# Two rings of gathered rows, index copies on VectorE, and longer lags between the steps of a graph network

## The edit

The rows get two rings of 17 columns in all stages but s2. Indices have eight buffers, and VectorE copies them, ahead of its other steps; it also clears the rings. GpSimd only waits for the indices and gathers. A step that another engine feeds runs with a lag of one group more than that step. The default unrolling is eight. In g1 and s1 some banks are doubled, and in s1 the transposes of own rows are a step of their own.

```diff
-def over_groups(eng, stages, unroll=4):
+def over_groups(eng, stages, unroll=8):
...
+            self.rings = 1 if split else 2
+            self.rows = ph.tile("rows", [P, self.rings * K, width])
...
-            self.index = ph.pair("index", [P, BATCHMAX], U32, n=4)
+            self.index = ph.pair("index", [P, BATCHMAX], U32, n=2 * SG)
...
+        def ring(self, q):
+
+            return K * (q.e // SG) if self.rings == 2 else 0
+
+        def clear(self, dve):
+
+            for n in range(self.rings):
+                dve.memset(self.rows[:, n * K:(n + 1) * K, :], 0.0).then_inc(self.cleared, 1)
+
+        def aim(self, dve, q):
+
+            if not is_first(q.t, self.rings * SG):
+                if self.halves:
+                    dve.wait_ge(self.ready, q.t - 3)
+                else:
+                    dve.wait_ge(self.summed, q.t - (7 if q.r == SG - 1 else 6))
             a, b = self.batch(q)
-            pool.tensor_copy(self.index[q.r][:, 0:b - a], col(idx, q.m * K + a, b - a)).then_inc(self.indexed, 1)
+            dve.tensor_copy(self.index[q.e][:, 0:b - a], col(idx, q.m * K + a, b - a)).then_inc(self.indexed, 1)
...
-            if is_first(q.t, SG):
-                pool.wait_ge(self.cleared, q.t + 1)
-            else:
-                wait_for(pool, self.summed, self.freed(q))
+            if is_first(q.t, self.rings * SG):
+                pool.wait_ge(self.cleared, q.t // SG + 1)
             wait_for(pool, self.indexed, q.t + 1)
...
-            over_groups(pool, [(0, lambda q: self.aim(pool, q)), (1, lambda q: self.gather(pool, q))])
+            over_groups(pool, [(0, lambda q: self.gather(pool, q))])
...
+        def on_vector(self, dve, stages):
+
+
+            self.clear(dve)
+            over_groups(dve, [(0, lambda q: self.aim(dve, q))] +
+                        [((3 if self.halves else 4) + lag, stage) for lag, stage in stages])
...
-                over_groups(pe, [(1, sums), (2, dense)])
+                over_groups(pe, [(1, flip), (2, sums), (4, dense)])
...
-                over_groups(pe, [(4, gates), (3, sums)], XS)
+                over_groups(pe, [(5, gates), (3, sums)], XS)
...
-                over_groups(act, [(1, open_), (2, weigh), (4, gate), (4, candidate), (3, hold)], XS)
+                over_groups(act, [(4, hold), (6, candidate), (1, open_), (2, weigh), (5, gate)], XS)
...
-                over_groups(dve, [(1, look), (4, blend), (2, choose), (4, move)], XS)
+                e.on_vector(dve, [(2, choose), (1, look), (6, move), (5, blend)])
```

More of the change, by code:

```diff
@@ L114, in __init__ @@
         self.r = d % 4
+        self.e = d % 8
         self.m = self.use(4)
@@ L601, in build_program, with __init__ @@
     class EdgeRows:
-        def __init__(self, ph, table, width, split=False, hot=None):
+        def __init__(self, ph, table, width, split=False):
             self.table, self.width = table, width
-            self.rows = ph.tile("rows", [P, K, width])
+            self.rings = 1 if split else 2
+            self.rows = ph.tile("rows", [P, self.rings * K, width])
             if split:
                 self.hi, self.lo = ph.tile("hi", [P, K, width], F32R), ph.tile("lo", [P, K, width], F32R)
+            self.halves = split
             self.onehot = ph.tile("onehot", [P, K, WMAX], F32R if split else F32)
-            self.index = ph.pair("index", [P, BATCHMAX], U32, n=4)
+            self.index = ph.pair("index", [P, BATCHMAX], U32, n=2 * SG)
             self.cleared = ph.sem("rows_cleared")
             self.indexed = ph.sem("index_copied")
-            self.gathered = ph.sems("rows_gathered", SG)
+            self.gathered = ph.sems("rows_gathered", 2 * SG)
             self.split = ph.sem("rows_hi")
@@ L649, in gather @@
                 pool.indirect_dma_start(
-                    out=self.rows[:, k, :], out_offset=None, in_=self.table[0:NPAD, :],
-                    in_offset=bass.IndirectOffsetOnAxis(ap=self.index[q.r][:, k - a:k - a + 1], axis=0),
-                    bounds_check=NPAD - 1, oob_is_err=False).then_inc(self.gathered[q.r], 16)
+                    out=self.rows[:, self.ring(q) + k, :], out_offset=None, in_=self.table[0:NPAD, :],
+                    in_offset=bass.IndirectOffsetOnAxis(ap=self.index[q.e][:, k - a:k - a + 1], axis=0),
+                    bounds_check=NPAD - 1, oob_is_err=False).then_inc(self.gathered[q.e], 16)
         def fetch(self, pool):
-            over_groups(pool, [(0, lambda q: self.aim(pool, q)), (1, lambda q: self.gather(pool, q))])
+            over_groups(pool, [(0, lambda q: self.gather(pool, q))])
         def arrived(self, eng, q):
@@ L660, in arrived @@
             c, d = self.batch(q)
-            eng.wait_ge(self.gathered[q.r], q.m * (16 * (b - a)) + 16 * (d - c))
+            eng.wait_ge(self.gathered[q.e], q.use(8) * (16 * (b - a)) + 16 * (d - c))
         def free(self, eng, q):
             if not is_first(q.t, SG):
-                eng.wait_ge(self.summed, self.freed(q))
+                eng.wait_ge(self.summed, q.t - (3 if q.r == SG - 1 else 2))
         def take_hi(self, act, q):
@@ L697, in fetched, with sum_by_feature @@
             pe.wait_ge(self.ready, q.t + 1)
-        def sum_by_feature(self, pe, q, banks, close=True, parts=None):
+        def sum_by_feature(self, pe, q, banks, close=True):
             todo = pieces(q.r, not (isinstance(q.t, int) and q.t >= T // SG * SG))
-            sources = parts or (self.rows,)
             for h, to in enumerate(banks):
                 for i, (k, a, b, off) in enumerate(todo):
-                    for s, part in enumerate(sources):
-                        last = pe.matmul(to[:, a:b], part[:, k, h * P:(h + 1) * P],
+                    sources = ((self.hi, k), (self.lo, k)) if self.halves else ((self.rows, self.ring(q) + k),)
+                    for s, (part, at) in enumerate(sources):
+                        last = pe.matmul(to[:, a:b], part[:, at, h * P:(h + 1) * P],
                                          self.onehot[:, k, off:off + b - a], start=(i + s == 0),
@@ L746, in invert @@
             dve.wait_ge(self.rooted, q.t + 1)
+            if not is_first(q.t):
+                dve.wait_ge(self.applied, q.t - 1)
             dve.reciprocal(self.rstd[q.u][:, :], self.std[q.u][:, :]).then_inc(self.link2, 1)
@@ L1180, in _ @@
             def _(sp):
-                def loads(q):
-                    load(sp, q, own_rows[q.u][:, :], own_group(t_x0, q.t), loaded[q.u], e.summed)
-                    load(sp, q, scale_row[q.u][:, :], row_of(dinv_d, q.t), loaded[q.u], agged)
                 over_groups(sp, [
[L1187 to L1190, removed]
+                    (0, lambda q: load(sp, q, own_rows[q.u][:, :], own_group(t_x0, q.t), loaded[q.u], e.summed)),
+                    (1, lambda q: load(sp, q, scale_row[q.u][:, :], row_of(dinv_d, q.t), loaded[q.u], agged)),
+                    (6, lambda q: load_x(sp, q, xin, loaded_x, rested)),
+                    (7, lambda q: store(sp, q, group_of(t_h0[0:NPAD, :], q.t), hout[q.u][:, :], scaled, st_h)),
+                    (8, lambda q: store(sp, q, group_of(r1, q.t), rout[q.u][:, :], rested, st_r))])
                 all_stored(sp, st_h, st_r)
@@ L1208, in up @@
                     pe.wait_ge(agged, q.t + 1)
-                    if not (isinstance(q.t, int) and q.t < 1):
-                        pe.wait_ge(relued, q.t)
+                    if not is_first(q.t):
+                        pe.wait_ge(relued, q.t - 1)
                     for h in range(2):
-                        last = pe.matmul(bank[2 + h][:, :], w1_s[:, h * P:(h + 1) * P], agg[q.u][:, :],
+                        last = pe.matmul(bank[2 + 4 * q.u + h][:, :], w1_s[:, h * P:(h + 1) * P], agg[q.u][:, :],
                                          start=True, stop=True)
@@ L1225, in down @@
                     last.then_inc(lowered, 1)
-                over_groups(pe, [(1, sums), (2, up), (3, down)])
+                over_groups(pe, [(1, sums), (5, down), (3, up)])
             @block.scalar
@@ L1235, in relu @@
                     for h in range(2):
-                        last = act.activation(hid[q.u][:, h, :], bank[2 + h][:, :], ACT.Relu,
+                        last = act.activation(hid[q.u][:, h, :], bank[2 + 4 * q.u + h][:, :], ACT.Relu,
                                               bias=b1_c[:, h:h + 1])
@@ L1249, in scale @@
                     last.then_inc(scaled, 1)
-                over_groups(act, [(2, relu), (3, scale)])
+                over_groups(act, [(4, relu), (6, scale)])
             @block.vector
@@ L1276, in rest @@
                        .then_inc(rested, 1)
-                over_groups(dve, [(0, lambda q: e.prepare(dve, q)), (1, scale_sums), (4, rest)])
+                e.on_vector(dve, [(2, scale_sums), (0, lambda q: e.prepare(dve, q)), (7, rest)])
     def gcn_second():
@@ L1300, in _ @@
                 over_groups(sp, [
```

(86 more changed lines are left out.)

11 lines of the change are left out of this document (1 added, 10 removed).

## What the kernel has to compute

```python
edge_index = jnp.stack([src, dst])
x = _layernorm(x + gcn(x, edge_index, W1, b1, W2, b2))        # 2 GCN layers, 128 -> 256 -> 128
x = _layernorm(x + sage(x, ws0, wn0, b0, ..., src, dst))      # 3 SAGE layers, 128 -> 256 -> 256 -> 128
x = _layernorm(x + attend(x, edge_index, W_msg, W_att, ...))  # gated messages, a GRU step, batch norm
x = _layernorm(x + conv(x, edge_index, W_neigh, W_self, ...))

# what every layer has at its core
segment_sum(h[src], dst, num_segments=n)
# of the attention layer
att = sigmoid(xs @ W_att[:d] + xd @ W_att[d:] + b_att)
messages = (xs @ W_msg + b_msg) * att
aggregated = segment_sum(messages, dst, num_segments=num_nodes)
gi = aggregated @ W_ih.T + b_ih
gh = x @ W_hh.T + b_hh
r, z = sigmoid(i_r + h_r), sigmoid(i_z + h_z)
n = tanh(i_n + r * h_n)
h_new = (1.0 - z) * n + z * x
```

## The kernel as it stood

| what | value |
|---|---|
| median of 3 executions | 7149.68 us (7148.11 to 7162.92) |
| profiled execution, span | 7174.6 us, 7172.8 us |
| busy PE, DVE, ACT, POOL | 5207.0, 3739.9, 2642.5, 3237.2 us |
| mean granted TensorE clock | 0.852 |
| g2, from 1222 to 1885 us | 663 us, PE busy 375.81, clock 0.76 |
| batch norm, from 6180 to 6477 us | 297 us |
| cb, from 6477 to 7172 us | 695 us, PE busy 523.40, clock 0.86 |
| index copies on POOL (page's row of L638) | mean 277 ns |

### Its profile

How to read it: one execution, slowest core, us unless ns; L and a number is a source line. 1 busy time by engine, 2 the same in 40 slices (tenths; PEclk the granted TensorE clock), 3 DMA queues, 4 the chain that set the end, 5 groups by cost and what they waited for, 6 DMA issues and landing times. The chain is left out here.

```text
span 7172.8 us, 111236 instructions
## 1 busy us (share of the span) xinstructions
PE 5207.0 (73%) x27114; PEld 4016.9 (56%) x27114; DVE 3739.9 (52%) x11030; ACT 2642.5 (37%) x6404; POOL 3237.2 (45%) x3671
## 2 busy tenths in 40 slices
PE   2139997555688879999999866666767767546777
PEld 1127776444577767777777656553444444325766
DVE  9514444555455445555555455553444444584555
ACT  0253332444322222222222244453444444593334
POOL 0036665766555553333333366553333333105665
PEclk5569998777799989999999988888888888758888
DMA  0376665334455544444444345443333333493333
GB/s 26 116 253 206 208 209 173 116 119 118 129 173 171 173 159 143 149 146 150 150 146 150 108 131 139 137 140 114 95 102 93 99 97 99 148 300 112 115 111 112
DMA packets 523136, 1010.52 MB, mean 141 GB/s; under 512 B 110803, under 2 KB 118082, under 8 KB 519962
## 3 DMA queue, kind: packets, MB, share of 16 engines
q1 hardware_dynamic: 423194, 803.47, 34.2%
q0 software_dynamic: 99840, 205.88, 11.7%
HBM read 686.75 MB, written 335.49 MB: 143 GB/s over the span
## 5 line engine op out<-in xcount | busy, mean ns | idle before, releaser
L706 PE MATMUL bank<-g_onehot,g_rows 128*128 128x80 f32 (+9 forms) x2344 | 538.2, 389 | 360.5 <-DMA g_rows<-t_x,g_index 174.2
L706 PEld LDWEIGHTS bank<-g_onehot,g_rows 128*128 128x128 f32 x2344 | 460.5, 226 | 433.5 <-DMA g_rows<-t_x,g_index 174.7
L1805 PE MATMUL bank<-at_agg,wih_s 128*128 128x512 f32 x392 | 281.3, 808 | 377.4 <-ACT at_agg L1842 302.3
L649 POOL DMA_INDIRECT s_rows<-t_h,s_index x416 | 473.8, 1139 | 164.7 <-issue 99.5
L649 POOL DMA_INDIRECT at_rows<-t_m,at_index x416 | 441.1, 1060 | 175.5 <-issue 103.6
L649 POOL DMA_INDIRECT g_rows<-t_x,g_index x416 | 434.3, 1044 | 160.5 <-issue 105.0
L706 PE MATMUL bank<-s_onehot,s_rows 128*128 128x80 f32 (+9 forms) x2344 | 466.4, 352 | 52.5 <-DMA s_rows<-t_x,s_index 28.1
L649 POOL DMA_INDIRECT s_rows<-t_v,s_index x416 | 430.7, 1035 | 157.4 <-issue 108.6
L649 POOL DMA_INDIRECT s_rows<-t_x,s_index x416 | 422.9, 1017 | 164.0 <-issue 114.5
L638 POOL COPY s_index<-idx 128x5 uint32 (+5 forms) x294 | 81.3, 277 | 920.8 <-PE bank L1505 667.7
L649 POOL DMA_INDIRECT g_rows<-t_h,g_index x416 | 430.3, 1034 | 133.0 <-issue 108.4
(11 more groups left out here) (308 smaller groups left out, 12706.7 us busy)
## 6 DMA issues: line engine op xcount, KB each, us to landing
s_scale<-inv_d SPq DMA_DIRECT2D x196, 256.0 KB
t_h<-s_hout SPq DMA_DIRECT2D x98, 512.0 KB
s_own<-t_h SPq DMA_DIRECT2D x98, 512.0 KB
t_m<-s_mout SPq DMA_DIRECT2D x98, 264.0 KB
at_own<-t_m SPq DMA_DIRECT2D x98, 264.0 KB
t_x<-sx_out SPq DMA_DIRECT2D x98, 256.0 KB, 3.6
g_own<-t_x SPq DMA_DIRECT2D x98, 256.0 KB
g_scale<-dinv_d SPq DMA_DIRECT2D x98, 256.0 KB
```

The lines of the kernel that those rows point to most:

```text
L649: pool.indirect_dma_start(out=self.rows[:, k, :], out_offset=None, in_=self.table[0:NPAD, :], in_offset=bass.IndirectOffsetOnAxis(ap=self. ...
L706: last = pe.matmul(to[:, a:b], part[:, k, h * P:(h + 1) * P], self.onehot[:, k, off:off + b - a], start=(i + s == 0), stop=(close and i + ...
L1805: pe.matmul(bank[3 + g][:, :], wih_s[:, f], agg[q.u][:, :], start=True, stop=False)
```

## A guess before measuring

A loop, not an engine, was taken to bound the gathering stages; opened, each falls to its busiest engine. Gains of 368, 353, 135 and 60 us sum to 916, less 15% is 780: 6370 us, 8 in 10 between 6170 and 6690.

## On the chip

The kernel now needs 6.7% more time.

The changed kernel takes 7631.47 us (median of 8, 7616.74 to 7643.57) against 7153.7 us of the kernel before in the same runs: a ratio of 1.0668, 95% interval 1.0649 to 1.0688. It is slower by 6.7%; the forecast was 6370 us.

The account below looks back on a forecast made before the run.

Parts of the forecast that it names:

- The loop: In the gathering stages, GpSimd waits for the last sum before copying the next indices; opening this takes 368 us off attention.
- The strongest way to the other side: Index copies queued on VectorE behind waits hold gathers back; 686 copies at 277 ns add 190 us: 7340 us; slower 0.04.
- 700 us from its matmuls: First GCN layer: 649 us of matmuls at the scaled clock, stage put at 700 us, a gain of 60.
- 488 us from g2, s1, s3 and cb: Second GCN layer, third SAGE layer and combination together gain 353 us; first SAGE layer gains 135.
- GpSimd's 537 us of gathers: Where matmuls are few, GpSimd bounds the stage: 416 gathers at 1.29 us each, 537 us.
- s1's matmuls, put at 587 us: First SAGE layer: 638.84 us of matmuls scaled from clock 0.91 to 0.99; stage put at 630 us.
- The attention's size: Attention: 812 us of matmuls at the second SAGE layer's clock, put at 950 us because gate banks stay single: -368.

## Review

### Why the prediction was wrong

**The loop does not open in the attention (this is the main cause).** The prediction said that two rings and index copies on VectorE let GpSimd run four or more groups ahead, so the wait for the last sum goes and the attention falls from 1318 to 950 us. It took 1495. The buffers do allow it; the order in VectorE's queue does not. The index copy of a group waits for the sum seven groups back (at the fourth group of four, eight), and the one-hots for that sum were made only in VectorE's step just before. The copy stands ahead of the blend that TensorE needs before its next gates. So the wait blocks the engine that feeds the one it waits for: VectorE stood 701.8 us at the index copy, and TensorE 446.5 us at the blend. With that copy alone moved to the end of the step the attention took 887 us, TensorE's wait for the blend 16.1, and the kernel 7034.7, 597 us less than the change and 1.4% below the kernel before. The whole change lost 478 us, so this one order outweighs the loss. The Trainium skill (TensorE: Matmul & The Clock Gate, "Architectural detail: the array is 16× 32×32, not 1× 128×128") says that VectorE takes its instructions in strict order; the trace agrees: in the step read, VectorE stood idle for 10.81 us at the index copy, and the one-hots, the GRU's last step and the blend behind it all started after it.

**The strongest way to the other side was named, and judged too unlikely.** It said that index copies queued behind VectorE's waits hold the gathers back, for 7340 us, with 4% for slower. The place was right, and the gathers were held back (GpSimd waited 903.9 us in the attention for index copies), but the chain was another: more than the copy standing behind waits, it is the copy's own wait that holds up the work behind it. It priced a copy at 277 ns; on VectorE one took 0.17 us. Checking for each step on VectorE which engine waits for it, and what stands ahead of it, would have shown it from the diff.

**A lag that delays a load.** The prediction put g1 at 700 us from its matmuls, as if longer lags cost nothing; it took 1005. The load of the row that scales a group's sums, one SyncE step later, stands behind the next group's own-row load, which waits for the sum of the group just before. With that lag alone set back the kernel took 7498.6 us, 133 less, and g1 860. The other 100 us of g1 came back with the pause told of below (735 us). A lag can let a step wait less; this load it only started later.

**The other stages were not bound by the loop.** The prediction took 488 us from g2, s1, s3 and cb, since TensorE's matmuls at the full clock and GpSimd's 537 us of gathers would bound them. They lost 107 us in all (27, -9, 11 and 78). The step that failed is that engines share nothing but their waits: GpSimd's gathers cost TensorE time. This was tried on the kernel with the index copy of the attention and the load of g1 both put right (6881.25 us). With 98 gathers a stage instead of 416, five stages, g1 too, fell by 1190 us together, cb from 769 to 451; with 416 that moved almost no row they fell by 7; with a pause on GpSimd after each group's gathers, by 215. The matmul times that the prediction scaled to the full clock were not reached: s1's matmuls, put at 587 us, took 648 at a granted clock of 0.91 in the changed kernel, and 588 at 0.98 only with 98 gathers; cb's took 545 at 0.81 and 428 at 0.98. TensorE's pauses come on top. The clock has two levels (2.4 and 1.2 GHz): at one run of fourteen gathers in cb it stood at 1.00 until TensorE stopped and at 0.50 just after the run. The Trainium skill (TensorE: Matmul & The Clock Gate, "HAM oscillation — how this bites in real kernels") says that idle gaps bring the lower clock; the trace agrees.

The pauses were there to be read. In cb of the kernel before, TensorE was idle for 148 us without a wait that the profile shows, most of it at two lines:

```profile
PE bank L2056 <- issue: 76.0, 86, 1.9
PE bank L2058 <- issue: 60.4, 80, 1.9
```

**What was right.** The attention's size, once its queue was in order: with the index copy last it took 887 us at a clock of 0.97, with 814.5 us of matmuls, against 950 forecast from 812 us of matmuls. s2 moved by 20 us, where nothing was forecast.

**What stays open.** Why unbroken gathers on GpSimd stop TensorE was not found: no wait in the trace names it. The gathers that moved almost no row set off as many packets as the others (13312 in cb), so whether the instruction or its packets do it is not shown. Fetching of instructions by DMA is not the cause: with both put right, no packet of an instruction queue moved in cb from 6290 to 6850 us, where the stops shown lie. Why the change loses 78 us in cb against the kernel before is not settled either. TensorE's idle time without a wait was no longer than before there (115 us against 148), but it also waited 51 us for one-hots and 26 for ScalarE, and its matmuls took 27 us longer at the lower clock. Making the one-hots earlier in VectorE's step took these waits away, the idle time without a wait rose to 178 us, and cb gained only 14.

### What to carry to other kernels

When a step moves to another engine's queue, ask what stands behind it there and who waits for that: a wait for an engine must not be put ahead of the work that feeds the same engine. A buffer deep enough for running ahead is worth nothing until the order of every queue lets it. Before a stage is put down to its busiest engine, take one activity away and see what the others give back.

### What the runs showed of the hardware

More work on GpSimd made the kernel faster. A clear of 128x640 (0.65 us) after each group's gathers, with a wait for it, broke runs of up to 14 gathers into runs of 3 to 5, and took 215 us off (6881 to 6666). Without it TensorE stopped some 8 us into such a run and issued single matmuls 0.7 to 1.7 us apart until it ended. This holds beyond the one run: over all runs in cb but the first, TensorE was idle for at most 10% of the time in the first six gathers of a run, for 29% in the seventh, 61% in the eighth and 85% in the ninth. Where the gathers moved almost no row these were at most 9, 28, 54 and 72%. In the kernel before, with runs of 5 to 10 gathers, the idle share rose from at most 6% in the first five to 30 and 63% in the next two. In the attention, where the runs are of 3 to 5 gathers, TensorE was busy for 92% of the time with the index copy last.
